# Mask sums of a graph attention kernel in four column groups of TensorE instead of two

**Trace summary.** How to read it: one execution, slowest core, us unless ns; L and a number is a source line. 1 busy time by engine, 2 the same in 40 slices (tenths; PEclk the granted TensorE clock), 3 DMA queues, 4 the chain that set the end, 5 groups by cost and what they waited for, 6 DMA issues and landing times.

```text
span 1387.5 us, 10708 instructions
## 1 busy us (share of the span) xinstructions
PE 1186.2 (85%) x3144; PEld 482.2 (35%) x3144; DVE 1135.5 (82%) x1355; ACT 1080.1 (78%) x1623; POOL 81.6 (6%) x77
## 2 busy tenths in 40 slices
PE   6899999999970378888898798889788887889996
PEld 3333333333320133334333233333333333344443
DVE  1126767877888999999999999998999899897673
ACT  2347678878977899988988889887897889886760
POOL 0000000000010000100010000001000030020010
PEclk8899999999985699999999999999999999999999
DMA  9567778887873335344353344334343444324310
GB/s 283 177 204 248 263 245 283 268 267 271 274 255 124 127 147 189 122 172 150 129 194 106 131 173 159 126 140 167 127 148 141 152 141 154 115 84 147 110 54 8
DMA packets 73761, 235.01 MB, mean 169 GB/s; under 512 B 12208, under 2 KB 21808, under 8 KB 67680
## 3 DMA queue, kind: packets, MB, share of 16 engines
q1 hardware_dynamic: 73696, 234.28, 48.5%
HBM read 229.86 MB, written 4.39 MB: 169 GB/s over the span
## 4 chain that ended last, share of the span: by engine, by line
PE 41%; ACT 25%; DVE 18%; issue 13%; DMA 1%; SPq 0%; DVEq 0%; POOLq 0%; POOL 0%; ACTq 0%
PE ps_all L618 17%; ACT weights L534 16%; PE ps_all L692 12%; ACT logits L514 8%; DVE products L963 8%; DVE logits L859 6%; PE ps_all L628 5%; PE ps_all L643 2%; PE ps_all L716 1%; DVE holes L844 1%; PE ps_all L645 1%; PE ps_all L702 1%; DVE heads L986 1%; ACT shift L512 1%; PE ps_all L659 0%
## 5 line engine op out<-in xcount | busy, mean ns | idle before, releaser
L692 PE MATMUL ps_all<-products,x_sb 128*128 128x512 f32 x1536 | 712.2, 616 | 164.8 <-DVE products L963 164.0
L534 ACT ACTIVATE weights<-neg_max_bc,e_col 128x512 f32<-128x512 f32 x768 | 485.9, 708 | 18.2 <-DVE products L963 16.2
L963 DVE TENSOR_TENSOR products<-weights,chunks 128x1536 f32<-128x1536 f32 x256 | 446.6, 1765 | 63.7 <-ACT weights L534 41.4
L692 PEld LDWEIGHTS ps_all<-products,x_sb 128*128 128x128 f32 x1536 | 290.6, 195 | 576.9 <-issue 384.6
L514 ACT ACTIVATE logits<-logits,shift 128x2048 f32<-128x2048 f32 (+1 forms) x159 | 310.8, 1954 | 5.2
L859 DVE CUSTOM_DVE_ANT_0 logits<-holes,neg_e_bc,neg_max 128x2048 f32<-128x2048 bf16 (+2 forms) x147 | 280.3, 1915 | 10.7 <-issue 9.1
L618 PE MATMUL ps_all<-chunks,x_sb 128*128 128x512 f32 x512 | 259.9, 631 | 5.3 <-DMA row_pick_sb<-in_row_pick 5.3
L859 DVE CUSTOM_DVE_ANT_0 logits<-holes,neg_e_bc 128x2048 f32<-128x2048 bf16 (+2 forms) x96 | 174.6, 1824 | 14.7 <-DMA neg_e_bc<-neg_e 13.6
L478 ACT ACTIVATE masks<-chunks 128x1024 bf16<-128x1024 f32 x128 | 129.8, 1044 | 59.8 <-PE ps_all L628 31.4
L618 PEld LDWEIGHTS ps_all<-chunks,x_sb 128*128 128x128 f32 x512 | 90.5, 195 | 126.7 <-issue 126.5
L788 DVE TENSOR_SCALAR masks<-masks 128x1024 bf16<-128x1024 bf16 x128 | 54.5, 432 | 76.1 <-ACT masks L478 76.0
(11 more groups left out here) (95 smaller groups left out, 456.9 us busy)
## 6 DMA issues: line engine op xcount, KB each, us to landing
chunks<-in_adj_t SPq DMA_DIRECT2D x256, 512.0 KB, 3.4
row_sb<-in_adj SPq DMA_DIRECT2D x47, 1024.0 KB, 5.6
row_sb<-in_adj SPq DMA_DIRECT2D x22, 512.0 KB, 4.8
neg_e_bc<-neg_e SPq DMA_DIRECT2D x8, 768.0 KB, 8.1
neg_max_bc<-stats SPq DMA_DIRECT2D x8, 768.0 KB, 4.7
scale_bc<-stats SPq DMA_DIRECT2D x8, 768.0 KB, 4.9
row_sb<-in_adj SPq DMA_DIRECT2D x6, 768.0 KB, 4.4
x_sb<-in_x SPq DMA_DIRECT2D x4, 512.0 KB, 8.5
```

The lines of the kernel that those rows point to most:

```text
L534: return nc.scalar.activation(weight, neg_max_bc[:, g % 2, k, :], ACT.Sigmoid, bias=e_col[:, column:column + 1])
L692: last = nc.tensor.matmul(ps_u[g % 2][k], x_sb[:, s, :], products[:, c % SETS, k, :], start=(s == 0), stop=(s == TILES - 1))
L963: nc.vector.tensor_tensor(own, weights[:, c % SETS, :, :], slot.unsqueeze(1).broadcast_to([P, HEADS, W]), ALU.mult)\
```

**Old kernel.**

- median of 3 runs: 1388.37 us
- the profiled execution's own time: 1389.27 us
- its span in the trace: 1387.5 us
- PE busy: 1186.2 us (85%)
- DVE busy: 1135.5 us (82%)
- ACT busy: 1080.1 us (78%)
- DMA, mean over the span: 169 GB/s

**Computes.**

```python
support = adj_without_diagonal @ x
edge_output = gru_cell(support, x, edge weights)
for each of 3 heads:
    hW = x @ W
    hp = (adj > 0) @ hW                      # "mask sums"
    hm = (adj < 0) @ hW
    e_plus  = leaky_relu(concat([hp, hm], 1) @ a, 0.2)
    e_minus = leaky_relu(concat([hm, hp], 1) @ a, 0.2)
    att = where(adj > 0, e_plus[None, :], -9e15)
    att = where(adj < 0, e_minus[None, :], att)
    edge_support += (softmax(att, axis=1) * adj) @ hW / 3
node_output = gru_cell(edge_support, x, node weights)
out = layernorm(x + diag * edge_output + diag * node_output)
```

**Patch.** Each j-tile of a pair now has its own two column groups: the even tile's sums go to rows 0 to 63 of the bank as before, the odd tile's to rows 64 to 127. The copy takes 128 rows, and `row_pick` is stacked twice, so that its matmul adds the two halves.

```diff
-            row_pick_sb = sb1("row_pick_sb", [2 * UCOLS, CROWS])
-            pm_sb = sb1("pm_sb", [2 * UCOLS, 2, W])
+            row_pick_sb = sb1("row_pick_sb", [4 * UCOLS, CROWS])
+            pm_sb = sb1("pm_sb", [4 * UCOLS, 2, W])
...
                     for j in range(2):
-                        t = 2 * q + j
                         for m in range(2):
-                            last = nc.tensor.matmul(ps_pm[g % 2][m * UCOLS:(m + 1) * UCOLS, :], u_all[:, t, :], masks[:, n % MASKS, m, j, :],
-                                                    start=(t == 0), stop=(t == TILES - 1), skip_group_check=True)
+                            first = (2 * j + m) * UCOLS
+                            last = nc.tensor.matmul(ps_pm[g % 2][first:first + UCOLS, :], u_all[:, 2 * q + j, :], masks[:, n % MASKS, m, j, :],
+                                                    start=(q == 0), stop=(q == PAIRS - 1), skip_group_check=True)
                     last.then_inc(chunk_done, 1)
...
-                        nc.vector.tensor_copy(pm_sb[:, g % 2, :], ps_pm[g % 2][0:2 * UCOLS, :]).then_inc(pm_copied, 1)
+                        nc.vector.tensor_copy(pm_sb[:, g % 2, :], ps_pm[g % 2]).then_inc(pm_copied, 1)
...
-        "row_pick": row_pick, "eye": _np.eye(P, dtype=_np.float32),
+        "row_pick": c(_np.concatenate([row_pick, row_pick])), "eye": _np.eye(P, dtype=_np.float32),
```

**After the run.** Run time went down by 1.5%.

The changed kernel takes 1368.39 us (median of 4 runs, 1366.25 to 1370.08), the kernel before 1389.06 us (median of 4). The ratio is 0.985, with a 95% interval of 0.9832 to 0.9867: faster by 20.7 us. The profiled execution took 1366.25 us, its span is 1364.5 us, and it is the fastest of the four, so differences of spans overstate the gain by about 2 us.

A forecast was written before the change was run, and what follows sets the result against it. TensorE was taken to bound phase one from 100 us on. 28 us saved, less 4 for the first 100 us and 4 for row-work bursts, is 20 us: 1368 us, 8 times in 10 between 1361 and 1383.

The forecast's parts named there:

- The term of 28 us: Phase one, mask matmuls: with four column groups all four run at once, saving 0.22 us in each of 128 chunks, 28 us.
- That it lies on the path: Phase one from 100 us: TensorE alone is the chain of waits, 2.45 us per chunk, so the 0.22 us saved count.
- The 4 us off for the first 100 us: First 100 us: PE isn't always busy and chunks wait for loads and first columns, so 4 us of gain are lost.
- The 4 us off for bursts of row work: Phase one: ScalarE at 92% and VectorE at 88% still fit, but row work sometimes holds masks back, losing 4 us.
- What follows keeps its length: After phase one: the rest starts earlier by the gain that is left and takes as long as before.
- The rival: Mask matmuls: four moving streams aren't fed at full pace, each chunk costs 0.05 us more, about 1395 us; slower given 0.04.
- One date: End of phase one in the kernel before: the forecast put it at about 393 us.

**Why the prediction was right.**

1368 us was predicted and 1368.39 us measured. The main cause is the one that it named: the second pair of mask matmuls waited for the column groups of the first, and with groups of its own it runs beside them. The four take 0.40 us from start to end instead of 0.61, one takes 0.39, and TensorE's busy time for them fell from 80.4 to 52.0 us. With a single group used twice again, and the other three matmuls as in the change, the four took 0.61 us and the kernel 1386.23 us. What in a group the later matmul waits for is open: it brings new weights as well as new data, and no run tells the two apart.

**The term of 28 us (0.22 us for each of 128 chunks) was right.** It came from subtracting the duration of one matmul (386 ns) from the time of all four (0.61 us). The traces show 28.4 us less busy time. In both kernels VectorE and ScalarE were then relieved of most of their row work (64 columns of each piece for 512 to 2048, called thin below), and from the first mask matmul to the last the changed one took 352.2 us and the other 380.8: 28.5 us less. The term is made up a little otherwise than the forecast had it. A usual chunk got 0.21 us shorter (2.45 to 2.24); a chunk in front of a row pick got 0.31 us shorter, since the row pick too starts earlier; and the four sets behind a wait of 1.9 us, which had taken 1.03 or 1.04 us at the lower clock, took 0.62 or 0.40.

**That it lies on the path was right.** TensorE was busy in 50.00 of 50 us and its chain held nothing but its own matmuls; the last mask matmuls moved from 397.84 to 375.52 us. The page of the profile could mislead here: at 85% over the whole span TensorE looks little busier than VectorE at 82%. The windows decide.

**The 4 us off for the first 100 us were wrong.** The step said that chunks there wait for loads and first columns, so that shorter mask matmuls gain less. But even there TensorE was the slowest link nearly all the time: from the first mask matmul until 100 us its only gaps are three of 1.9 us each, in both kernels. They follow the matmuls that make the next small columns, and so they come behind TensorE's own work, so that they start earlier too: the last of them ended 47.5 us after the first mask matmul before (64.68 us) and 44.0 us after it now (61.94 us). The copy of the first group's sums came 3.5 us earlier (75.62 to 72.11 us) although the first mask matmul started 0.7 us later: 4.2 us for the 16 chunks and the three that follow before the copy, which is what 0.22 us each gives. The 0.7 us is the spread of the first loads, and nothing of the change: with thin row work it was the changed kernel whose first mask matmul came earlier, at 17.16 us for 18.23.

**The 4 us off for bursts of row work were right in kind and too small.** With thin row work the changed kernel's phase one is 5.4 us shorter (352.2 instead of 357.6 us from the first mask matmul to the last), that of the kernel before is not (380.8 and 380.6). The trace with full row work shows the loss: in four of the groups TensorE waits 0.31 to 0.86 us for masks and then 0.19 us for the rows of e from VectorE, 3.05 us in all. After one of these gaps the granted clock falls to 0.58 over 4 us, and four support matmuls take 3.57 instead of 1.91 us, 1.66 more. Gaps and clock make 4.7 of the 5.4 us. The chain of waits ahead of that gap, kernel after (start, us, what):

```profile
211.93 3.49 ACT logits L514 x6
215.42 0.95 ACT masks L478
...
216.39 0.06 DVE masks L789
...
216.74 0.68 DVE e_rows L801
...
217.46 1.05 PE ps_all L660 x8
```

ScalarE works off three exponents, each with its read of the sum (six pieces), before it writes the next signs; VectorE's mask and the rows of e follow. The mean load (42.15 us of 50) had room, the order of the work had not. The forecast had put the load higher, at 92% for ScalarE and 88% for VectorE, and it took a chunk with its finishing work for 2.78 us. The row picks of the kernel before lie 46.34 us apart (176.50 and 222.84 us), which is 2.90 for each of 16 chunks. In the changed kernel from 100 to 370 us ScalarE was busy for 84% and VectorE for 78% of the time.

**"What follows keeps its length" was off by 1.4 us.** VectorE comes to the end of phase one with row work still in hand; TensorE waits 3.00 us for the copy of the last sums instead of 1.62. From the last mask matmul to the first weights it is 70.4 us where it was 68.9. The rest, from the first weights to the end, is 920.7 us before and 918.6 after; in the other traces, which don't change that part, it lay between 919.1 and 921.7 us, so these 2.1 us are not read as an effect.

The sum as measured: 28.5 us less 5.5 lost to the row work is 23.0 us in phase one; with 1.4 lost behind it 21.6 us remain. The medians give 20.7, the two profiled executions 23.0; those two differ by 21.6 less the 0.7 us of the first load plus the 2.1 us behind the first weights, and both of these are spread. The forecast of 20 us held two allowances of 4 us. One was unneeded, the other about 3 us too small with the wait behind it (5.5 and 1.4 us against 4); their errors nearly cancel, so that the closeness of the agreement, 1368 for 1368.39, is luck.

The rival, that four streams of moving data slow each other and a chunk costs 0.05 us more (about 1395 us in all), is refuted: with the odd tile's two matmuls left out, the remaining two took 0.39 us against 0.40 for four, and the kernel 1371.8 us, no less. One date was misread without harm: the last mask matmuls of the kernel before start at 397.84 us and not at 393.

**What to carry to other kernels.**

Where small matmuls write fewer than 128 rows, compare the time of a run of them with the duration of one: if a second set to the same column groups starts later than the first (here by 0.22 us), give independent partial sums column groups of their own and let the matmul that reads them add the parts (here a selection matrix stacked twice). This pays where TensorE is busy throughout in that stage, which windows show and the mean over the span does not. Then look at the engines that feed it, at their bursts and the order of their work rather than at their mean load: busy for 84 and 78% of the time from 100 to 370 us, ScalarE and VectorE took back 5.5 of 28.5 us here.

**What was not expected of the hardware.**

A float32 matmul with 7 columns of weights, the row pick, doesn't wait for all matmuls ahead of it. In the kernel that used one group twice, it started at 222.01 us together with a mask matmul in group 1, 0.23 us after three others; in the changed kernel it starts 0.22 us after its four mask matmuls; in the kernel before it started 0.54 us after the first of them. The changed kernel's rows:

```profile
208.37 0.40 PE L629 MATMUL ps_all<-masks,u_all 128*32 128x512 bf16 x4
208.59 1.02 PE L654 MATMUL ps_all<-pm_sb,row_pick_sb 128*7 128x512 f32 x2
```

The row pick writes to another PSUM bank than the mask matmuls, so in these traces its start follows the column group that it shares with them, and not the rows that they sum into. That isn't the whole of it: in the kernel before, 0.22 us until the second pair starts and 0.22 us behind it would make 0.44 us, and the other 0.10 us stays open. A support matmul, which takes all 128 columns, follows four mask matmuls in four groups after 0.33 us.

A gap of about a microsecond can be followed by a stretch at the lower clock, but isn't each time: after 0.86 and 0.19 us idle around 217 us four support matmuls took 3.57 instead of 1.91 us; after 0.66 and 0.19 us around 263 us they took 1.9 as before.
